# A decoder layer over four batches: one batch's feed-forward cut into pieces beside the next batch's attention quads

## The chip, the cores and the metric

The kernel runs on one core of one Trainium2 chip. The metric is the device time of one execution in microseconds (us); of three runs of the kernel before the median is 1673.23 us, from 1665.27 to 1674.05. TensorE is the matrix engine (PE in the profile, its weight loads PEld), VectorE is DVE, ScalarE is ACT, GpSimd is POOL, and SP is the engine that issues the transfers (DMA). Everything is float32.

## The reference, cut to what matters

Four batches (B = 4) of 1024 tokens (N) with 256 channels (C). The layer has three residual steps, each behind a layer norm:

```python
def _L0_attn_ref(x, wq, wk, wv, wo):        # 16 heads of 16 channels
    q, k, v = (_split_heads(x @ w.T, 16) for w in (wq, wk, wv))
    diff_sq = maximum(q_norm_sq + k_norm_sq - 2.0 * qk, 0.0)
    denom = maximum((1.0 - q_norm_sq) * (1.0 - k_norm_sq), 1e-06)
    distance = arccosh(maximum(1.0 + 2.0 * diff_sq / denom, 1.0))
    out = softmax(-distance, axis=-1) @ v
    return out @ wo.T
x = x + _L0_attn_ref(_layernorm(x), ...)
x = x + _L0_xattn_ref(_layernorm(x), ctx_768, ...)   # 16 heads over 77 context rows
x = x + _L0_ffn_ref(_layernorm(x), ...)   # one expert of 8 per batch, 256 -> 1024 -> 256, relu
```

The weight of a pair, exp(-arccosh(z)), is z - sqrt(z*z - 1). The expert of a batch is chosen from the mean of the normed tokens, so its weights W1, b1, W2, b2 can only be loaded when the third norm is there.

## The kernel before, in words

All engines run their own program, one `@block` function each; they meet on semaphores (`after(engine, name, n)` waits until the semaphore of that name has come to n). A batch goes through these stages, in TensorE's order (lines of the kernel before):

- **Front** (`front_transposes`, `front_project`, `front_turn`, `front_gmat`, L951 to L1013): the normed tokens, in eight tiles of 128 (T), are transposed and projected to q, k, v. ScalarE squares them (L443) and places them as features, 18 rows a head (L446, L447), VectorE adds up norms (`front_features`, L607 to L637) and scales the features (L635). Then 16 turns (L998, copied out by ScalarE at L454) put the features into the layouts `qT` and `kT`, and four G products (L1009, masked by VectorE at L642) prepare the linear part of the sum.
- **Quads** (`scores`, L1018, and `weigh`, L1031): 64 quads a batch; a quad is four heads x 128 keys x 512 queries. TensorE computes z - 1 for the four heads with 18 rows each, one in each row group of the array (L1027), into PSUM banks 0, 1 and a pair of 2 to 5. ScalarE squares head one (`square`, L464, two heads in every fourth quad), VectorE moves the others (L727, L729) and squares one (L734), GpSimd squares two (L360), ScalarE takes the root of all four (`take_root`, L472, two quads behind), and TensorE weighs v with it into PSUM bank 6 (L1042), in column groups, `LAG` = 3 quads behind its scores; `root` has `NBUF` = 4 buffers. Eight quads make a half (512 queries of a group of four heads). At the end of each, VectorE transposes the accumulator (`acc_out`, L651), and only then TensorE begins the next half with the G product (L1038). The reciprocal, the division (L659) and the transposition back (`back`, L668) follow in the next quads. The order of halves is group after group, both query halves of each.
- **Output projection** (`o_project`, L1048): eight tiles; each contracts four tiles of `oT`, one for each group of four heads, in which 16 of 32 rows of a head are used (`wo_pad` has zeros for the rest). VectorE adds the residual (L682) and takes the statistics of the norm (L562). All of it lies behind the last scores; three tiles go between the last weighings.
- **Cross-attention** (`x_scores` L1101, `x_turn` L1113, `x_weigh` L1125): eight tiles, against prepared matrices `Mb` and `Nb` loaded by SP at the batch's start. Under it the next batch's statistics are taken.
- **Third norm and the next front**: the next batch's transpositions and projections, the current batch's transpositions (L947), then the routing (L1158, L832 to L834), after which SP loads the expert's weights (L300 to L303).
- **Feed-forward**: hidden products (L1175, 16 of 128 x 512 results, two products each, four PSUM banks in turn; relu by ScalarE, L533), in whose loop the next batch's turns stand (`SIDE`), and eight tiles of y (L1191, eight products each; the addition by VectorE, L843), with the next batch's G products ahead of the first four.
- **Meeting** (`batch_end` L207, `all_meet` L275): every engine drains and signals, SP clears all semaphores of the batch, and all go on. The first three batches are one loop (`all_batches`, L201), the last is written out a second time.

At each batch's start a flag (`load_flag`) decides between the quads and a general branch, which these inputs do not take. SP's order in a batch: wait for the previous store, load `Mb` and `Nb`, load the next x (after `o_res`), load the expert's weights, store the result in two halves. GpSimd's order: its squares, the addition of `bo`, the presets of the next features (L351), the addition of b2 (L370).

Of the kernel before, what the change touches and what calls it, by code (L numbers as in the profile page):

```python
# [9 lines left out]
ALU = mybir.AluOpType  # L10
# [9 lines left out]
def decoder_layer(nc, x, ctx_in, wq, wk, wv, wo, Wq, Wk, Wv, Wo, bo, Wr, br, W1, b1, W2, b2, out):  # L20
# [10 lines left out]
    G = H // 4  # L31
    QW = 512
# [6 lines left out]
    LAST = NKEY - (PT - 1) * P  # L39

    ctx = ExitStack()
    with ctx:
        def sb(name, shape, dt=F32):
# [6 lines left out]
        woT = sb("woT", [P, G, C])  # L50
# [5 lines left out]
        x_raw = sb("x_raw", [P, T, C])  # L56
        x_res = sb("x_res", [P, T, C])
        xT = sb("xT", [P, CT, N])
        arena_a = sb("arena_a", [P, T * 2 * H * S])

        feat = arena_a[:, :].rearrange("p (w g t j s) -> p w g t j s", w=2, g=G, t=T, j=4)
        m_w = CT * NKEY
        Mb = arena_a[:, 0:m_w].rearrange("p (c k) -> p c k", c=CT)
        Nb = arena_a[:, m_w:m_w + PT * C].rearrange("p (i o) -> p i o", i=PT)
        pT = arena_a[:, m_w + PT * C:m_w + PT * C + 2 * PT * P].rearrange("p (b i q) -> p b i q", b=2, i=PT)
        v_aug = sb("v_aug", [P, T, H, S])

        NF = D + 2
        arena_b = sb("arena_b", [P, 2 * G * N])
        arena_s = sb("arena_s", [P, 7680])  # L70
        g_sums = arena_b[:, 0:G * N].rearrange("p (g n) -> p g n", g=G)
        kT = arena_s[:, 0:G * N].rearrange("p (g n) -> p g n", g=G)
        hT = arena_b[:, :].rearrange("p (f n) -> p f n", f=FT)
        oT = sb("oT", [P, G, N])
        qT = oT
        NBUF = 4
        LAG = 3
        arena_t = sb("arena_t", [P, NBUF * 4 * QW])
        x_hat = arena_t[:, NBUF * 4 * QW - T * C:].rearrange("p (t c) -> p t c", t=T)
        root = arena_t[:, :].rearrange("p (b j q) -> p b (j q)", b=NBUF, j=4)  # L80
        xT_next = arena_t[:, CT * FF + FT * C:CT * FF + FT * C + CT * N].rearrange("p (c n) -> p c n", c=CT)
        sq = arena_s[:, G * N:G * N + 2 * 2 * C].rearrange("p (b c) -> p b c", b=2)

# [5 lines left out]
        g_kT = arena_t[:, 7 * QW + 2 * S:7 * QW + 2 * S + P]  # L89

# [4 lines left out]
        w_nat = arena_b[:, 0:3 * CT * C].rearrange("p (w c i) -> p w c i", w=3, c=CT)  # L95
        wo_pad = arena_b[:, 2048:2048 + CT * G * P].rearrange("p (c g j s) -> p c g j s", c=CT, g=G, j=4)
        WqT = arena_b[:, 4096:4096 + HP * C].rearrange("p (h c) -> p h c", h=HP)
        ctxT = arena_b[0:CEH, 6144:6144 + 2 * B * NK].rearrange("p (c b k) -> p c b k", c=2, b=B)
        ctx_sb = arena_b[0:NK, 3072:3072 + B * CE].rearrange("p (b c) -> p b c", b=B)
        kx = arena_t[:, 0:HP * B * NK].rearrange("p (h b k) -> p h b k", h=HP, b=B)  # L100
        vx = arena_t[:, HP * B * NK:2 * HP * B * NK].rearrange("p (h b k) -> p h b k", h=HP, b=B)
        prob = arena_t[:, 0:3 * NKEY].rearrange("p (b k) -> p b k", b=3)
        W1_sb = arena_t[:, 0:CT * FF].rearrange("p (c f) -> p c f", c=CT)
        W2_sb = arena_t[:, CT * FF:CT * FF + FT * C].rearrange("p (f o) -> p f o", f=FT)
# [4 lines left out]
        rows_of = sb("rows_of", [P, QW // S, S])  # L109
        recip_den = sb("recip_den", [P, QW // S])  # L110
# [18 lines left out]
        n_stage = [oT[0:NK, :, :].rearrange("p g n -> p (g n)").rearrange("p (h o) -> p h o", h=H),  # L129
                   arena_s[0:NK, 0:H * C].rearrange("p (h o) -> p h o", h=H)]  # L130
        m_stage = arena_s[:, 0:B * NKEY].rearrange("p (b h k) -> p b h k", b=B, h=H)
        SETS = (("m", 0, 1), ("n", 0, 0), ("m", 1, 1), ("n", 1, 0), ("n", 2, 1), ("n", 3, 0))

        def stored_before(n, st):

            return sum(which == st for _, _, which in SETS[:n])

        PS = ctx.enter_context(nc.psum_tensor("PS", [P, 8, 512], F32))

        LAST_SUMS = G * QH - 1  # L140
        TH = T // 2

        def o_bank(t):

            return PS[:, 7 if t < TH or t % 2 else 5, 0:C]

        def tr_bank(i, t):

            return PS[:, t % 2 + (6 if i == 0 and t >= TH else 0), 0:C]

        def pair_bank(q):

            return 2 + 2 * (q % 2)

        def second_by_scalar(q):

            return q % 4 == 0

        def by_vector(q):

            return sum(not second_by_scalar(i) for i in range(q))
# [3 lines left out]

# [4 lines left out]

            scored=QUADS, squared=QUADS, z_second=by_vector(QUADS), z_pair=QUADS, z_sq_pair=QUADS, z_sq_second=by_vector(QUADS), rooted=QUADS, pv=QUADS,
            acc_out=G * QH, inverse=G * QH, shared=G * QH, o_ready=LAST_SUMS + 4,
            x_res_free=1, oproj=T, o_res=T,
# [6 lines left out]
            xs=2, rsc=1, route=1, w1_in=32, w2_in=32, b1_tr=1, b1_out=1, b2_added=1,  # L180
            h_prod=2 * FT, h_out=2 * FT, y=T, y_res=T,
            dve_step=100,
            batch_done=4,
# [3 lines left out]
                ("kv_weights", "weights", "setup", "ctx_tr", "ctx_out", "wtr", "wtr_out", "kvx", "kvx_out", "mn", "m_out", "n_out", "stored0", "stored1")}  # L187
        SETUP_STEPS = 15
        go, gone, stored = (ctx.enter_context(nc.semaphore("s_" + k)) for k in ("go", "gone", "stored"))
# [3 lines left out]
        first, last_sem = sem["x_in"].num, sem["batch_done"].num  # L193
        assert last_sem - first == len(sem) - 1

        def after(eng, name, n):

            assert 0 < n <= PER[name]
            eng.wait_ge(sem[name], n)

        def all_batches(eng, batch):  # L201

            with eng.Fori(0, B - 1) as b:
                batch(b, b + 1)
            batch(B - 1, None)
# [12 lines left out]
        def every_key_tile(eng, body):  # L218

# [5 lines left out]
        def load_flag(eng):  # L225

            return eng.value_load(fast_flag[0:1, 0:1], min_val=0, max_val=1)

        SIDE = {f: [("turn", 2 * f - 12), ("turn", 2 * f - 11)] for f in range(6, 14)}  # L230
        SIDE[0] = [("low", 0)]

        N_WEIGHT_DMAS = 1 + 3 + CT * G + 1 + 3

        block = ctx.enter_context(nc.Block())

        @block.sync
        def _(sp):
            def load_x(b):  # L240
                sp.dma_start(x_raw[:, :, :], x[bass.ds(b, 1)].rearrange("a (t p) c -> p (a t) c", p=P)
                             ).then_inc(sem["x_in"], 16)

# [7 lines left out]
            sp.wait_ge(once["setup"], 1)  # L251
            for c in range(CT):
                for g in range(G):
                    sp.dma_start(wo_pad[:, c, g, :, 0:D], wo[c * P:(c + 1) * P, g * 4 * D:(g + 1) * 4 * D]
                                 .rearrange("p (j d) -> p j d", j=4)).then_inc(once["weights"], 16)
# [19 lines left out]
            def all_meet():  # L275

                after(sp, "batch_done", 4)
                sp.sem_clear(range(first, last_sem + 1))
                sp.sem_inc(go, 1)
                sp.wait_ge(gone, 4)  # L280
                sp.sem_clear(go)
                sp.sem_clear(gone)
# [949 lines left out]
```

## Time and profile before

| | us |
|---|---|
| median of 3 runs | 1673.23 |
| lowest and highest run | 1665.27, 1674.05 |
| the profiled execution | 1657.86 |
| its span, first to last instruction | 1656.0 |

The profile is of one execution. Its page has the busy time of each engine, the chain that ended last, and the costliest groups of instructions with the idle time of their engine just before them; the trace behind it can be asked for a timeline (start, duration, engine, line, operation, out <- in, count, and in brackets the idle time before it and what released it) and for the busy time in stretches.
### The profile page before, as it was taken

The page shows a single profiled execution, that of the slowest core. Times are in us where ns is not written, and L with a number is a line of the kernel's source. Part 1 is how long each engine was busy: PE and PEld are TensorE (multiplying, and loading weights), DVE is VectorE, ACT ScalarE, POOL GpSimd, SP SyncE. Part 2 cuts the span into 40 slices and gives each one's busy share as a digit, 9 for nine tenths or more (in the row PEclk, how much of TensorE's full clock was granted, in tenths as well). Part 3 has the DMA queues.
Part 4 walks back from the last instruction along what each step waited for, and adds up shares of the span by engine and source line. Part 5 has one row for each costly group of instructions (what it writes and reads, how often), then busy time and mean ns, then how long its engine had stood idle before and what let it go on. Part 6 is the DMA issues. An engine that isn't in the chain of part 4 may idle for free.

```text
span 1656.0 us, 20465 instructions
## 1 busy us (share of the span) xinstructions
PE 1444.0 (87%) x7956; PEld 749.3 (45%) x7956; DVE 999.3 (60%) x1512; ACT 899.4 (54%) x1049; POOL 617.7 (37%) x299
## 2 busy tenths in 40 slices
PE   7778888899997888889998888889999888888968
PEld 5542111477573111267656111157757211136736
DVE  1246888676503888767521788867640488866610
ACT  3446999433422999722440899932351499962220
POOL 1105888300102888610100788820110488841010
PEclk9898999999997999999999899999999699999989
DMA  5601000000102000000102000000010200000010
GB/s 149 239 6 61 1 1 1 27 1 0 55 1 88 1 1 1 2 26 1 55 1 79 10 1 1 1 27 1 1 55 13 75 1 1 1 2 0 1 54 26
DMA packets 34070, 44.17 MB, mean 27 GB/s; under 512 B 5321, under 2 KB 30237, under 8 KB 33949
## 3 DMA queue, kind: packets, MB, share of 16 engines
q1 hardware_dynamic: 33949, 42.60, 7.8%
q8 instruction: 71, 1.16, 0.3%
q14 instruction: 50, 0.41, 0.1%
HBM read 28.31 MB, written 14.29 MB: 26 GB/s over the span
## 4 chain that ended last, share of the span: by engine, by line
PE 66%; ACT 15%; DVE 9%; issue 8%; DMA 2%; DVEq 0%; SPq 0%; ACTq 0%
PE PS L1027 10%; ACT arena_t L472 10%; PE PS L1042 9%; PE PS L1125 8%; PE PS L1175 7%; PE PS L1101 7%; PE PS L1191 7%; PE PS L966 3%; PE PS L1053 3%; PE PS L1038 2%; PE PS L1009 2%; PE PS L998 2%; PE PS L1113 2%; PE PS L974 1%; DVE arena_t L727 1%
## 5 line engine op out<-in xcount | busy, mean ns | idle before, releaser
L360 POOL TENSOR_TENSOR arena_t<-arena_t 128x1024 f32<-128x1024 f32 x256 | 559.1, 2188 | 420.8 <-DVE arena_t L729 419.0
L472 ACT ACTIVATE arena_t<-arena_t 128x2048 f32<-128x2048 f32 x256 | 487.0, 1904 | 0.9 <-POOL arena_t L360 0.9
L729 DVE TENSOR_SCALAR arena_t<-PS 128x1024 f32<-128x1024 f32 x256 | 310.9, 1214 | 58.3 <-PE PS L1027 58.3
L1027 PE MATMUL PS<-oT,arena_s 18*128 18x512 f32 x2048 | 310.1, 676 | 33.7 <-issue 17.6
L1042 PE MATMUL PS<-arena_t,v_aug 128*32 128x512 f32 x2048 | 279.1, 617 | 58.7 <-ACT arena_t L472 47.5
L464 ACT ACTIVATE arena_t<-PS 128x512 f32<-128x512 f32 (+1 forms) x256 | 179.2, 700 | 220.6 <-PE PS L1027 220.6
L1027 PEld LDWEIGHTS PS<-oT,arena_s 18*128 18x128 f32 x2048 | 84.2, 192 | 261.7 <-ACT arena_t L464 208.3
L727 DVE TENSOR_SCALAR arena_t<-PS 128x512 f32<-128x512 f32 x192 | 130.3, 678 | 79.1 <-PE PS L1027 79.1
L1042 PEld LDWEIGHTS PS<-arena_t,v_aug 128*32 128x32 f32 x2048 | 40.6, 109 | 266.6 <-ACT arena_t L472 206.7
L1101 PE MATMUL PS<-arena_a,xT 128*128 128x308 f32 x512 | 142.0, 431 | 11.5 <-DVE arena_t L808 11.5
L1125 PE MATMUL PS<-arena_a 128*128 128x256 f32 (+1 forms) x640 | 143.3, 380 | 1.9 <-ACT arena_a L502 1.9
L502 ACT ACTIVATE arena_a<-PS 128x512 f32<-128x512 f32 (+1 forms) x96 | 47.0, 524 | 176.0 <-PE PS L1113 174.8
L351 POOL MEMSET arena_a<- 128x128 f32 (+2 forms) x16 | 17.5, 1097 | 311.2 <-PE PS L1125 240.3
L734 DVE TENSOR_TENSOR arena_t<-arena_t 128x512 f32<-128x512 f32 x192 | 130.2, 678 | 0.0
L1125 PEld LDWEIGHTS PS<-arena_a 128*128 128x128 f32 (+1 forms) x640 | 119.4, 190 | 18.0 <-ACT arena_a L502 2.9
L1101 PEld LDWEIGHTS PS<-arena_a,xT 128*128 128x128 f32 x512 | 98.4, 193 | 47.2 <-issue 9.7
L1175 PE MATMUL PS<-xT,arena_t 128*128 128x512 f32 x256 | 116.7, 600 | 1.1 <-ACT b_sb L529 1.1
L1191 PE MATMUL PS<-arena_t,arena_b 128*128 128x256 f32 x512 | 112.7, 379 | 0.9 <-ACT arena_b L533 0.9
L1191 PEld LDWEIGHTS PS<-arena_t,arena_b 128*128 128x128 f32 x512 | 96.3, 190 | 14.2 <-issue 1.7
L843 DVE TENSOR_TENSOR x_res<-PS,x_res 128x256 f32<-128x256 f32 x32 | 13.6, 425 | 135.3 <-PE PS L1191 135.3
L803 DVE TENSOR_REDUCE pmax<-PS 128x16 f32<-128x1232 f32 x32 | 46.1, 1441 | 61.1 <-PE PS L1101 61.1
L533 ACT ACTIVATE arena_b<-PS,b_sb 128x512 f32<-128x512 f32 x64 | 44.0, 687 | 69.4 <-PE PS L1175 69.4
(109 smaller groups left out, 1376.6 us busy)
## 6 DMA issues: line engine op xcount, KB each, us to landing
arena_t<-in_L_ffn_W_dram SPq DMA_DIRECT2D x8, 1024.0 KB, 8.0
m_cols_dram<-arena_s SPq DMA_DIRECT2D x2, 2464.0 KB
arena_a<-m_cols_dram SPq DMA_DIRECT2D x4, 1232.0 KB, 6.4
arena_a<-n_rows_dram SPq DMA_DIRECT2D x4, 1152.0 KB, 8.3
x_raw<-in_x_dram SPq DMA_DIRECT2D x4, 1024.0 KB, 5.4
out_dram<-x_res SPq DMA_DIRECT2D x8, 512.0 KB, 2.8
n_rows_dram<-oT SPq DMA_DIRECT2D x3, 1232.0 KB
n_rows_dram<-arena_s SPq DMA_DIRECT2D x1, 1232.0 KB
```

What stands on the lines that cost most here:

```text
L360: pool.tensor_tensor(zt, zt, zt, ALU.mult).then_inc(sem["z_sq_pair"], 1)
L464: act.activation(root[:, q % NBUF, 0:n * QW], PS[:, 0:n, :].rearrange("p j q -> p (j q)"), ACT.Square, bias=1.0).then_inc(sem["squared"], 1)
L472: act.activation(root[:, q % NBUF, :], root[:, q % NBUF, :], ACT.Sqrt, bias=-1.0).then_inc(sem["rooted"], 1)
L727: dve.tensor_scalar(z_second, PS[:, 1, :], 0.0, 1.0, ALU.max, ALU.add).then_inc(sem["z_second"], 1)
L729: dve.tensor_scalar(root[:, q % NBUF, 2 * QW:4 * QW], PS[:, pair_bank(q):pair_bank(q) + 2, :].rearrange("p j q -> p (j q)"), 0.0, 1.0, ALU ...
L734: dve.tensor_tensor(z_second, z_second, z_second, ALU.mult).then_inc(sem["z_sq_second"], 1)
L1027: mm = pe.matmul(PS[:, bank, :], kT[j * S:j * S + NF, g, kt * P:(kt + 1) * P], qT[j * S:j * S + NF, g, qh * QW:(qh + 1) * QW], start=True, ...
L1042: mm = pe.matmul(acc[j * S:(j + 1) * S, :], v_aug[:, kt, 4 * g + j, :], root[:, q % NBUF, j * QW:(j + 1) * QW], start=False, stop=(kt == T ...
L1101: last = pe.matmul(PS[:, i, 0:4 * NK], xT[:, c, t * P:(t + 1) * P], Mb[:, c, 4 * i * NK:4 * (i + 1) * NK], start=(c == 0), stop=(c == CT - 1))
L1125: last = pe.matmul(PS[:, 6 + t % 2, 0:C], pT[0:n, t % 2, k, :], Nb[0:n, k, :], start=(k == 0), stop=(k == PT - 1))
L1175: last = pe.matmul(PS[:, f % 4, :], W1_sb[:, c, ft * P:(ft + 1) * P], xT[:, c, half * 512:(half + 1) * 512], start=(c == 0), stop=(c == CT ...
L1191: last = pe.matmul(PS[:, 4 + t % 2, 0:C], hT[:, f, t * P:(t + 1) * P], W2_sb[:, f, :], start=(f == 0), stop=(f == FT - 1))
```

## The change

The loop over three batches and the meetings go: four batches are written out one after another, and every semaphore counts on (`after` takes the batch's number b and adds b times the count of a batch). The feed-forward of batch b - 1 is done beside the quads of batch b: one hidden product (half of a result) in each of quads 2 to 33 behind the scores and ahead of the weighing, all through PSUM bank 7, and a quarter of a y tile (two products) in quads 34 to 41, 46 to 49 and 54 to 61; y tiles 5 to 7 come after the quads. Only the last batch has its feed-forward by itself. The relu of every second hidden result goes to VectorE, the others stay on ScalarE. The order of halves becomes all groups of the first query half, then all of the second; so the first four output projections (quads 42 to 45), their norm and their transpositions (quads 50 to 53) lie beside the quads too, and the first scores of the cross-attention follow the last scores directly. `share` and `back` put two groups into one tile (16 rows each where zeros were), so that a projection contracts two tiles, not four. `LAG` is 4 and `NBUF` 5. The next batch's turns and G products follow its projections and have nothing beside them. b2 is added by GpSimd tile by tile beside quads 9 to 23, odd ones. SP loads `Mb` and `Nb` once the front's norms are there, stores batch b - 1 after its y, then loads x of b + 1 into the other of two x buffers.

```diff
-        NBUF = 4
-        LAG = 3
+        NBUF = 5
+        LAG = 4
+        RLAG = 2
...
+        BIAS_AT = 1
+        HIDDEN_AT = 2
+        Y_AT = (34, 38, 46, 54, 58)
+        O_AT = 42
+        TURN_AT = 50
+        YQ = len(Y_AT)
...
-        def after(eng, name, n):
+        def after(eng, name, n, b):
             assert 0 < n <= PER[name]
-            eng.wait_ge(sem[name], n)
+            eng.wait_ge(sem[name], PER[name] * b + n)
...
-        def batch_end(eng):
-            eng.drain().then_inc(sem["batch_done"], 1)
-            eng.wait_ge(go, 1)
-            eng.sem_inc(gone, 1)
...
+            for b in range(B):
+                after(sp, "norm", T, b)
+                if b:
+                    after(sp, "xo", T, b - 1)
+                sp.dma_start(Mb, ...)
...
+                if b:
+                    store_out(b - 1)
+                    sp.wait_ge(stored, 32 * b)
+                if b + 1 < B:
+                    load_x(b + 1)
+                after(sp, "route", 1, b)
...
+                def share(i):
+                    g = i % G
+                    after(dve, "inverse", i + 1, b)
+                    dve.tensor_tensor(pair_rows[:, :, (g % 2) * D:(g % 2 + 1) * D], rows_of[:, :, 0:D],
+                                      recip_den[:, :, None].to_broadcast([P, QW // S, D]), ALU.mult
+                                      ).then_inc(sem["shared"], 1)
...
+                def beside(q):                      # VectorE
+                    s, y = hidden_slot(q), y_slot(q)
+                    if b and s is not None and s % 4 == 3:
+                        hidden_out(b - 1, s // 2, PS[:, 7, :])
+                    if b and y is not None and y[1] == 3:
+                        y_residual(b - 1, y[0])
+                    if O_AT <= q < O_AT + TH:
+                        o_residual(q - O_AT)
...
+            def hidden_beside(b, s):                # TensorE
+                if s % 2 == 0:
+                    f = s // 2
+                    if f == 0:
+                        after(pe, "b1_out", 1, b)
+                    elif f % 2:
+                        after(pe, "h_act", (f + 1) // 2, b)
+                    else:
+                        after(pe, "h_dve", f // 2, b)
+                hidden_part(b, s, PS[:, 7, :])
...
+            def y_part(b, t, part, place):
+                for f in (2 * part, 2 * part + 1):
+                    last = pe.matmul(place, hT[:, f, t * P:(t + 1) * P], W2_sb[:, f, :],
+                                     start=(f == 0), stop=(f == FT - 1))
...
                 def scores(q):
-                    g, qh, kt = q // (QH * T), q // T % QH, q % T
+                    g, qh, kt = q // T % G, q // (T * G), q % T
...
-                    for g in range(G):
-                        last = pe.matmul(o_bank(t), oT[:, g, t * P:(t + 1) * P], woT[:, g, :],
-                                         start=(g == 0), stop=(g == G - 1))
+                    for g in range(GP):
+                        last = pe.matmul(o_place(t), qT[:, 2 * g, t * P:(t + 1) * P], woT[:, g, :],
+                                         start=(g == 0), stop=(g == GP - 1))
...
+                    for q in range(QUADS + LAG):
+                        if q < QUADS:
+                            scores(q)
+                            beside(q)
+                        if q >= LAG:
+                            weigh(q - LAG)
...
+                x_scores(0)
+                if b:
+                    after(pe, "y_res", YQ, b - 1)
+                for t in range(TH, T):
+                    o_project(t)
+                if b:
+                    for t in range(YQ, T):
+                        after(pe, "o_res", t, b)
+                        for part in range(4):
+                            y_part(b - 1, t, part, y_place(t, False))
+                x_scores(1)
...
+                if b + 1 < B:
+                    front_project(b + 1, range(3, T))
+                    front_turns(b + 1)
+                    front_gmat(b + 1)
```

## Rows read from the trace of the kernel before

**Rows 1.** The page's first part: busy time, share of the span, instructions.

```profile
PE 1444.0 (87%) x7956; PEld 749.3 (45%) x7956; DVE 999.3 (60%) x1512; ACT 899.4 (54%) x1049; POOL 617.7 (37%) x299
```

**Rows 2.** Windows: stretch, its length, busy time per engine, PEclk, DMA share, GB/s.

```profile
130.70:310.80 180.10, 154.88 (x1064) 37.57 (x1064) 147.56 (x194) 156.31 (x128) 139.78 (x64) 0.97 0.05 15
310.80:411.10 100.30, 90.66 (x424) 71.95 (x425) 69.19 (x114) 27.41 (x45) 4.51 (x1) 1.00 0.04 11
438.70:474.00 35.30, 34.82 (x129) 18.70 (x129) 10.24 (x11) 18.39 (x34) 2.46 (x1) 1.00 0.00 1
474.00:510.30 36.30, 35.01 (x192) 31.39 (x192) 4.56 (x12) 0.59 (x1) 0.00 (x0) 1.00 0.04 15
510.30:516.20 5.90, 0.02 (x4) 0.03 (x4) 0.00 (x0) 0.00 (x0) 0.00 (x0) 0.64 0.42 120
516.20:698.50 182.30, 157.09 (x1064) 38.04 (x1064) 147.55 (x194) 156.31 (x128) 139.76 (x64) 0.96 0.04 14
698.50:800.40 101.90, 92.13 (x428) 72.98 (x425) 69.30 (x114) 27.41 (x45) 4.51 (x1) 0.98 0.03 11
1288.80:1291.30 2.50, 0.00 (x0) 0.00 (x0) 0.03 (x1) 0.00 (x0) 0.00 (x0) 1.00 0.58 206
1291.30:1478.00 186.70, 162.63 (x1065) 38.77 (x1065) 147.73 (x194) 156.59 (x128) 139.80 (x64) 0.93 0.04 15
```

**Rows 3.** Timeline of one quad of the second batch.

```profile
539.79 0.68 DVE L734 TENSOR_TENSOR arena_t<-arena_t 128x512 f32<-128x512 f32 x1
...
540.35 0.59 ACT L464 ACTIVATE arena_t<-PS 128x512 f32<-128x512 f32 x1
540.39 0.68 DVE L727 TENSOR_SCALAR arena_t<-PS 128x512 f32<-128x512 f32 x1
...
540.50 1.07 PE L1042 MATMUL PS<-arena_t,v_aug 128*32 128x512 f32 x8 [0.23 <-ACT arena_t L472]
540.83 1.90 ACT L472 ACTIVATE arena_t<-arena_t 128x2048 f32<-128x2048 f32 x1
541.00 1.22 DVE L729 TENSOR_SCALAR arena_t<-PS 128x1024 f32<-128x1024 f32 x1
```

**Rows 4.** Timeline of TensorE at a change of half, first batch.

```profile
205.46 1.12 PE L1038 MATMUL PS<-oT,Gm 128*128 128x512 f32 x2 [0.89 <-DVE rows_of L651]
206.52 1.06 PE L1042 MATMUL PS<-arena_t,v_aug 128*32 128x512 f32 x8
207.51 1.14 PE L1027 MATMUL PS<-oT,arena_s 18*128 18x512 f32 x8
208.59 1.06 PE L1042 MATMUL PS<-arena_t,v_aug 128*32 128x512 f32 x8
```

**Rows 5.** Timeline of TensorE from the first front's last projection to the first scores.

```profile
100.63 1.03 PE L974 MATMUL PS<-wqkvT,arena_t 128*128 128x256 f32 x4
...
109.59 6.12 PE L998 MATMUL PS<-ident,arena_a 128*128 128x128 f32 x32 [6.46 <-DVE arena_a L635]
...
121.39 7.38 PE L1009 MATMUL PS<-v_aug,arena_a 128*128 128x128 f32 x64 [0.29 <-ACT arena_s L454]
130.66 0.71 PE L1027 MATMUL PS<-oT,arena_s 18*128 18x512 f32 x4 [1.89 <-issue]
```

**Rows 6.** Line 1175, last batch, 1600 to 1620: ns min/median/max, first and last start.

```profile
L1175 PE MATMUL PS<-xT,arena_t x48: 592/592/593, 1599.8 to 1619.9; 128*128 128x512 f32 x48
```

**Rows 7.** Timeline of TensorE at the tail of the second batch's quads.

```profile
688.70 1.07 PE L1042 MATMUL PS<-arena_t,v_aug 128*32 128x512 f32 x8 [0.23 <-ACT arena_t L472]
689.70 1.99 PE L1053 MATMUL PS<-woT,oT 128*128 128x256 f32 x8
691.62 1.07 PE L1042 MATMUL PS<-arena_t,v_aug 128*32 128x512 f32 x8
```

**Rows 8.** The page's costliest groups: busy, mean ns of one, idle before.

```profile
L843 DVE TENSOR_TENSOR x_res<-PS,x_res 128x256 f32<-128x256 f32 x32 | 13.6, 425 | 135.3 <-PE PS L1191 135.3
...
L533 ACT ACTIVATE arena_b<-PS,b_sb 128x512 f32<-128x512 f32 x64 | 44.0, 687 | 69.4 <-PE PS L1175 69.4
```

**Rows 9.** Windows of 10 us in the fourth batch's first quads, columns as in rows 2.

```profile
1310.00:1320.00 10.00, 10.00 (x48) 1.64 (x40) 5.62 (x8) 5.95 (x7) 5.30 (x3) 0.50 0.00 0
```

More of the change, by code:

```diff
@@ L379, in _, with front_std @@
+                if b + 1 < B:
+                    front(b + 1)
+            front(0)
+            for b in range(B):
+                batch(b)
+            for t in range(T):
+                add_b2(B - 1, t)
         @block.scalar
         def _(act):
-            def front_std():
-                after(act, "f_stats", 1)
+            def front_std(b):
+                after(act, "f_stats", 1, b)
                 act.activation(std[:, 1, :, 0], meanvar[:, 1, :, 1], ACT.Sqrt, bias=EPS).then_inc(sem["f_std"], 1)
@@ new lines, in front_turns @@
+            def front_turns(b):
+                after(pe, "nlow", 1, b)
+                pe.transpose(PS[0:1, 6, 0:P], norm_low[:, :], ident[:, :]).then_inc(sem["nlowT"], 1)
+                after(pe, "qk_out", T, b)
+                after(pe, "flag", 1, b)
+                for n, (w, g, half) in enumerate(TURNS):
+                    if n % (2 * G) == 0:
+                        after(pe, "scaled", w + 1, b)
+                    if n == 1 and b:
+                        after(pe, "route", 1, b - 1)
+                    if n >= 2:
+                        after(pe, "qk_ready", n - 1, b)
+                    for i in range(T // 2):
+                        last = pe.transpose(PS[:, 6 + n % 2, i * P:(i + 1) * P],
+                                            feat[:, w, g, half * T // 2 + i].rearrange("p j s -> p (j s)"), ident[:, :])
+                    last.then_inc(sem["turned"], 1)
@@ new lines, in batch @@
+                quads_read()
+                after(pe, "xt", TH, b)
+                after(pe, "mn_in", 48, b)
+                x_scores(0)
+                if b:
+                    after(pe, "y_res", YQ, b - 1)
+                for t in range(TH, T):
+                    o_project(t)
+                if b:
+                    for t in range(YQ, T):
+                        after(pe, "o_res", t, b)
+                        for part in range(4):
+                            y_part(b - 1, t, part, y_place(t, False))
@@ new lines, in _ @@
+            front_transposes(0)
+            front_project(0, range(T))
+            front_turns(0)
+            front_gmat(0)
+            for b in range(B):
+                batch(b)
+            bias_turn(B - 1)
+            after(pe, "b1_out", 1, B - 1)
+            for f in range(2 * FT):
+                if f >= 4:
+                    after(pe, "h_dve" if f % 2 else "h_act", (f - 4) // 2 + 1, B - 1)
+                for c in range(CT):
+                    hidden_part(B - 1, 2 * f + c, PS[:, f % 4, :])
@@ L1208 @@
+            hidden_done(B - 1)
+            for t in range(T):
+                if t >= 2:
+                    after(pe, "y_res", t - 1, B - 1)
+                for part in range(4):
+                    y_part(B - 1, t, part, y_place(t, True))
 _INS = ['x', 'ctx_768', 'L0_attn_wq', 'L0_attn_wk', 'L0_attn_wv', 'L0_attn_wo', 'L0_xattn_Wq', 'L0_xattn_Wk',
```

991 lines of the change are left out of this document (511 added, 480 removed).

## The prediction

> **What bounds the kernel now.** I read the page's first part first: TensorE is busy 87% of the span, VectorE 60%, ScalarE 54%, GpSimd 37% [rows 1]. An average of this kind mixes stages with different limits, so I cut the span where a line has its first or last instruction and asked for the busy time of each stretch [rows 2]. The reader is to see four kinds. In the quads (180.10, 182.30, the third batch like the second, 186.70 us) ScalarE is busy 156.3 and TensorE 155 to 163, nearly level. The rest of both attentions takes 100.30 and 101.90, TensorE busy about 91. The feed-forward, 35.30 and 36.30, has TensorE at 34.82 and 35.01 while ScalarE works 18.39 and 0.59; under it lie the next batch's turns and G products. In the meetings (5.90 twice, 2.50) nobody works.
>
> Then one quad on a timeline [rows 3]: ScalarE's square, 0.59, and root, 1.90, follow one another without a gap, and TensorE waits for the root before it weighs. ScalarE ends last there. TensorE alone needs 0.99 from a weighing to the next score and 1.08 from there to the weighing [rows 4], 2.06 to 2.07 a quad. At each change of half it waits 0.89 until VectorE has transposed the accumulator, and then the G product takes 1.06 to the next weighing [rows 4]. TensorE's own work in a batch's quads is thus 64 x 2.06 + 8 x 1.06 = 131.8 + 8.5 = 140.3 us of 182.30. **About 42 us are free there, some of it ramp and tail**, and that decides the case: what is to be put beside the quads is TensorE work, and more than that.
>
> **Removed from the path.** In three batches the feed-forward's stretches and the meetings go: 3 x (35.30 + 36.30) + 2 x 5.90 + 2.50 = 229.1 us [rows 2]. The last batch's feed-forward stays; its relus are shared by ScalarE and VectorE, but TensorE bounds it, so nothing changes.
>
> **What loses its cover.** The next batch's norms, scaling, 16 turns and 4 G products now stand alone, as they do ahead of the first batch, and that is the row to price them by [rows 5]: the last projection starts at 100.63 and takes 1.03; TensorE then idles until 109.59 (6.46 of it for VectorE's scaling) and turns; the G products start at 121.39 and take 7.38; the first score is at 130.66, with a meeting in between that goes. From 101.66 to 130.66 are 29.0; without the meeting I take 28.5. Three times: **+85.5**.
>
> **What the pieces cost in the quads of batches 2 to 4.** Added are 32 hidden pieces (a product of 512 columns each), 20 pieces of y and 4 projections (two products of 256 columns each): 56 of one size. Two rows give its price. Streaming alone, 48 instructions of the last hidden stage start between 1599.8 and 1619.9, 0.428 apart, and a product of 512 is two of them: 0.86 [rows 6]. Between a batch's last weighings, one projection, eight instructions of half the columns, takes from 689.70 to 691.62 [rows 7]: 1.92, where 4 x 0.428 are 1.71, so 0.21 is lost on the way in and out; and the G product between two weighings takes 1.06 [rows 4]. I take 1.06, as it is measured in the place in question. Four transposed tiles come in too, two products each at 2 x 0.115 (64 instructions in 7.38) [rows 5] and 0.2 for the change: 2 us. The sum is 140.3 + 56 x 1.06 + 2 = 201.7.
>
> The Trainium skill, TensorEngine Tiling (Array Packing), Key Properties, has a rule that speaks against the change: changing the tiling mode, as opposed to the tile, drains the TensorE. Scores use row groups, the weighing column groups, a piece the whole array; by that rule each piece pays a drain of its own, and by the streaming row alone 56 pieces would cost 48.2 instead of 59.4, 34 us less over three batches.
>
> On top come **waits**. All hidden pieces go through one bank, so at every second piece TensorE stands until ScalarE or VectorE has read it, and behind the piece stand the weighing and the next scores. From the end of scores(q), VectorE does 0.68 + 1.22 + 0.68 [rows 3], in half its cases the division of a half's rows (0.42, as for another addition of 256 columns [rows 8]), then the bank, 0.69 (what ScalarE takes for the same read) [rows 8]: 3.3 or 3.7 us. The next piece could start after 1.06 + 0.99 + 1.07 = 3.12. ScalarE does 0.59 + 1.90 + 0.69 = 3.2. So 0.2 and 0.6 on one side, 0.1 on the other, 4 us for the stage; y's additions (0.42) fit; the four projections put 0.85 a quad on VectorE for 2 us more: 6. The ramp leaves TensorE idle 2, the last two roots and weighing 2.4. Nor is the clock free: at 1310 to 1320 it is at 1.2 GHz (0.50) with TensorE 10.00 busy [rows 9], after the meeting; I allow 6 us of it, which cost 3. Sum **215**, three times, less 182.3, 182.3 and 186.7: **+93.7**.
>
> The first batch's quads get the 4 projections and transposed tiles (+3.7) but lose the three projections of 1.92 that stretch today's tail (-5.8): **-2**.
>
> The other engines have room under 215: ScalarE 156.3 + 8 x 0.69 + 4 short copies, 163; VectorE 147.6 + 8 x 0.69 + 5 x 0.42 + 4 x 0.85 + the norms, 161; GpSimd 139.8 + eight parts of b2 between squares (4.5 in all; its one operation for bo is 4.51 [rows 2]). SP's queue, all costed at nothing: M and N are loaded a whole front earlier than they are needed; W1, b1, b2 and W2 have the new front's 28.5 as cover; the store of the previous batch waits for its last y, some 20 us into the cross-attention, the load of x for that store, and the statistics that want x come half way, 40 us later. If that last cover were gone, VectorE would wait some 10 us a batch. The fifth buffer costs a quad without weighing, counted in the ramp.
>
> **Between the quads and the front.** Today five of eight projections lie there, 9.6 us; then four of half the size, 0.96 each, so -5.8, and four of eight tiles are already turned, -1.8: **-8** for the first batch. Batches 2 to 4 get three tiles of y, 24 products of 256 columns, 10.3: +3 for the three together, **+3**, the cover for the norm's latency included (four scores, projections and y stand ahead of the transpositions now).
>
> **The sum.** -229.1 + 85.5 + 93.7 - 2 - 8 + 3 = **-57 us**. The profiled execution took 1657.9 around its span of 1656.0, 0.9% under the median of the runs, 1673.23; by it the changed kernel takes 1601. I take the same 57 from the median: **1616**.
>
> **Rivals.**
> A. Pieces cost only their streaming and nothing waits. For it: 0.428; and TensorE waits for ScalarE in nearly every quad. Against: 1.06 and 1.92 between weighings. The quads take 198, 17 less each: 1565. Chance 0.12.
> B. The hand-overs wait three times as long (18 a stage, not 6), since what VectorE's queue slips stays in it: +36, 1652. For: VectorE needs 3.3 to 3.7 in the quads that hand over, more than 3.1. Against: on average it needs 2.5. Chance 0.17.
> C. Slower than before, by the clock. TensorE idles 6.46 us in the new front and the first quads are scattered; today ScalarE hides half of what a slow TensorE costs, but with pieces TensorE is the bound, and a us at 1.2 GHz costs a half. In the fourth batch the clock was low although TensorE was fully busy [rows 9]. From 44 us at the lower level in each of the three stages on, the whole gain is gone; with 66 it is 3 x 30 more: 1706. Against: the first two batches' quads have means of 0.97 and 0.96 [rows 2]. By the Trainium skill, TensorE: Matmul & The Clock Gate, part 1, activity releases the lower level, which speaks against it too. Chance 0.09.
> D. The uncovered chain and the dearer pieces together just eat the gain: within 0.5% of 1673 or a little above. Chance 0.07.
> That the general branch is taken would need another flag, and its computation is untouched.
>
> **How the numbers follow.** The forecast has 0.55. Faster by over 0.5% (below 1665; about what a measurement of this kernel can tell from no change): forecast, A and B, 0.84. Within 0.5%: 0.06, D. Slower: C and the rest of D, 0.10. The range runs from just above A's 1565 past B's 1652 to the edge of D: 1570 to 1664, and leaves out C, D and part of A.
>
> **What would show it.** Quads of batches 2 to 4 of some 215 us from first score to last weighing, TensorE busy over 93%; 3.1 us a quad with a piece; under 7 us a stage of waits for the hidden outputs; 28 to 29 from the last projection to the first score; no meeting; 92 after the quads in the first batch. Wrong: quads under 200 (pieces cheaper) or over 225 (waits, clock), a front over 32, the clock at 0.50 for more than 15 us at a time.

## The result: slower by 3%, where faster by 3% was forecast

The changed kernel takes **1719.62 us** (median of 4 runs, 1718.58 to 1721.86), the kernel before 1671.77 beside it (4 runs, 1665.27 to 1674.05): a ratio of 1.0303, 95% interval 1.0268 to 1.0339. The profiled execution's span is 1716.8, against 1656.0 before, and TensorE's mean granted clock is 0.908.

The page's first part of the kernel after, and its line of the granted clock in 40 slices:

```profile
PE 1529.5 (89%) x7824; PEld 738.2 (43%) x7824; DVE 1067.9 (62%) x1528; ACT 891.8 (52%) x1016; POOL 619.8 (36%) x326
...
PEclk9898776579998899999988999999988999999989
```

TensorE's share has risen as was hoped. What strikes is slices 5 to 8: tenths of 7, 7, 6, 5 in the first batch's quads, where nothing but four projections and four transposed tiles was added. So the stages, as windows (stretch, length, busy time of PE, PEld, DVE, ACT, POOL, then the granted clock, DMA share, GB/s), cut as in [rows 2]:

```profile
127.60:359.60 232.00, 209.29 (x1065) 45.38 (x1064) 163.05 (x202) 159.60 (x133) 139.34 (x64) 0.71 0.00 1
359.60:459.30 99.70, 88.92 (x394) 70.08 (x395) 68.05 (x104) 25.71 (x40) 4.50 (x1) 0.93 0.00 1
485.60:513.30 27.70, 19.51 (x136) 15.78 (x135) 10.03 (x14) 10.50 (x19) 0.00 (x0) 0.88 0.27 92
513.30:750.40 237.10, 217.69 (x1210) 62.65 (x1209) 170.77 (x215) 166.10 (x142) 145.15 (x72) 0.93 0.01 3
750.40:852.90 102.50, 95.92 (x442) 76.95 (x443) 67.39 (x106) 25.80 (x40) 4.52 (x1) 0.98 0.05 16
907.60:1142.50 234.90, 215.53 (x1210) 63.06 (x1209) 170.86 (x215) 166.10 (x142) 145.12 (x72) 0.93 0.01 3
1300.20:1535.10 234.90, 215.53 (x1210) 63.06 (x1209) 170.85 (x215) 166.10 (x142) 145.12 (x72) 0.93 0.01 3
```

The front (27.70) and the stretch behind the quads (99.70, 102.50) are near what was said. **All of the miss lies in the quads**: 232.00 for the first batch against 178, and 237.10, 234.90, 234.90 against 215: 54 and 62 us. The span is 118 over the sum of the forecast (+60.8 for -57), and these are 116 of it. The first batch has no pieces, so pieces can't be the cause; what it has in common with the others is the order of the quads.

A wait in the first batch's quads, on the timeline (start, length, engine, line, what it does, idle before and releaser):

```profile
166.25 2.27 POOL L355 TENSOR_TENSOR arena_t<-arena_t 128x1024 f32<-128x1024 f32 x1 [2.13 <-DVE arena_t L754]
166.69 2.12 DVE L667 TENSOR_TENSOR pair_rows<-rows_of,recip_den 128x256 f32<-128x256 f32 x1
168.73 0.68 DVE L752 TENSOR_SCALAR arena_t<-PS 128x512 f32<-128x512 f32 x1
169.51 1.60 PE L1110 MATMUL PS<-kq 18*128 18x512 f32 x8 [2.16 <-issue]
171.04 1.94 PE L1124 MATMUL PS<-arena_t,v_aug 128*32 128x512 f32 x8
```

L667 is the division of a half's rows (`share`), 256 columns. It takes **2.12 us**. It starts 0.44 after GpSimd's squaring and ends at 168.81, just behind the squaring's 168.52; TensorE has stood for 2.16. In the kernel before the same operation stands at a quad where it starts ahead of the squaring:

```profile
167.52 0.42 DVE L659 TENSOR_TENSOR rows_of<-rows_of,recip_den 128x256 f32<-128x256 f32 x1
...
167.68 2.00 POOL L360 TENSOR_TENSOR arena_t<-arena_t 128x1024 f32<-128x1024 f32 x1 [0.56 <-DVE arena_t L729]
```

0.42 us, and the squaring behind it is not slower than usual. Over the whole execution, the division's own row (ns min/median/max, first and last start) of the kernel before:

```profile
L659 DVE TENSOR_TENSOR rows_of<-rows_of,recip_den x32: 415/415/426, 167.5 to 1481.1; 128x256 f32<-128x256 f32 x32
```

and of the kernel after:

```profile
L667 DVE TENSOR_TENSOR pair_rows<-rows_of,recip_den x32: 424/2115/2118, 166.7 to 1538.2; 128x256 f32<-128x256 f32 x32
```

Seven of each batch's eight halves are divided inside the quads: 28 divisions, 1.7 longer each, 48 us of VectorE. All 32 together went from about 13.3 to 60.9, which bears that count out. The Trainium skill has the rule for it (SBUF — State Buffer, "Who interferes with whom"): VectorE and GpSimd share a pair of ports as an exclusive lock; a VectorE instruction with two inputs in SBUF contends with a GpSimd instruction that reads SBUF, and "Issue order, not op shape, decides who blocks." The traces of this case agree: 0.42 when it is issued 0.16 ahead of the squaring, 2.12 when it comes 0.44 behind.

**Why it moved.** The edit that I passed over is LAG from 3 to 4, which the fifth buffer allows. It puts `share` from the quads with q % 8 = 4 to those with q % 8 = 5. In the former ScalarE takes the second head's square, so VectorE goes straight from its move of the pair of heads to the division, as GpSimd, which that move releases, only starts. In the latter VectorE has the square of the second head between, and by then GpSimd holds the shared ports.

**And the clock.** After the wait, windows of 8 us in the kernel after:

```profile
164.00:172.00 8.00, 5.84 (x44) 1.17 (x40) 7.63 (x9) 5.53 (x6) 3.77 (x3) 0.88 0.00 1
172.00:180.00 8.00, 8.00 (x40) 1.44 (x32) 3.85 (x5) 5.42 (x5) 5.06 (x3) 0.50 0.01 2
180.00:188.00 8.00, 8.00 (x36) 1.44 (x32) 5.07 (x7) 5.02 (x5) 4.54 (x2) 0.50 0.00 1
188.00:196.00 8.00, 8.00 (x38) 1.70 (x34) 3.77 (x7) 4.56 (x5) 4.17 (x2) 0.63 0.00 0
```

TensorE is busy 8.00 of 8 at 1.2 GHz (0.50), and gets through 40 instructions where 60 are done at 2.4 GHz (same window in the kernel of the first experiment, below). The wait is 2 us, what follows it here lasts some 20. Not every such wait is followed by so much: batches 2 to 4 have seven late divisions each too, and their quads keep a mean clock of 0.93 where the first batch's have 0.71.

### The profile page after: what moved, and what is told of

It is laid out like the page before. It is cut to its first block, busy times and chain, and to the rows that moved or that the text cites. A ratio compares the mean times of both kernels' runs of the same rounds, so it can differ in the third digit from the quotient of the medians.

```text
span 1716.8 us, 20105 instructions
## 1 busy us (share of the span) xinstructions
PE 1529.5 (89%) x7824; PEld 738.2 (43%) x7824; DVE 1067.9 (62%) x1528; ACT 891.8 (52%) x1016; POOL 619.8 (36%) x326
## 4 chain that ended last, share of the span: by engine, by line
PE 71%; DVE 15%; ACT 6%; issue 5%; DMA 2%; POOL 1%; DVEq 0%; SPq 0%; ACTq 0%; POOLq 0%
PE PS L1110 14%; PE PS L1124 12%; PE PS L1200 8%; PE PS L1176 7%; PE PS L1061 7%; PE PS L1084 6%; PE PS L1015 3%; DVE arena_t L754 3%; DVE pair_rows L667 2%; DVE arena_t L752 2%; PE PS L1120 2%; PE PS L1038 2%; PE PS L1048 2%; PE PS L1188 2%; DVE arena_t L759 1%
## 5 line engine op out<-in xcount | busy, mean ns | idle before, releaser
L1110 PE MATMUL PS<-kq 18*128 18x512 f32 x2048 | 333.9, 725 | 28.1 <-issue 16.8
L1110 PEld LDWEIGHTS PS<-kq 18*128 18x128 f32 x2048 | 89.5, 204 | 281.1 <-issue 222.3
L1061 PE MATMUL PS<-xT,arena_w 128*128 128x512 f32 x256 | 151.0, 694 | 20.3 <-DVE arena_a L644 19.0
L1176 PE MATMUL PS<-arena_m,xT 128*128 128x308 f32 x512 | 147.3, 443 | 11.3 <-issue 11.0
L1200 PE MATMUL PS<-arena_m,arena_a 128*128 128x256 f32 (+1 forms) x640 | 143.3, 380 | 1.9 <-ACT arena_a L519 1.9
L1084 PE MATMUL PS<-arena_w,arena_a 128*128 128x256 f32 x512 | 131.1, 400 | 13.2 <-DVE x L651 5.3
L1200 PEld LDWEIGHTS PS<-arena_m,arena_a 128*128 128x128 f32 (+1 forms) x640 | 119.4, 190 | 18.1 <-ACT arena_a L519 2.9
L1084 PEld LDWEIGHTS PS<-arena_w,arena_a 128*128 128x128 f32 x512 | 93.5, 193 | 73.3 <-issue 40.6
L1176 PEld LDWEIGHTS PS<-arena_m,xT 128*128 128x128 f32 x512 | 101.7, 200 | 51.4 <-issue 20.5
L1038 PE MATMUL PS<-ident,arena_a 128*128 128x128 f32 x256 | 45.8, 331 | 27.3 <-DVE arena_a L630 25.1
```

The lines of the kernel that those rows point to most:

```text
L1061: mm = pe.matmul(bank, W1_sb[:, c, ft * P:(ft + 1) * P], xT[:, c, half * 512:(half + 1) * 512], start=(c == 0), stop=(c == CT - 1))
L1084: last = pe.matmul(place, hT[:, f, t * P:(t + 1) * P], W2_sb[:, f, :], start=(f == 0), stop=(f == FT - 1))
L1110: mm = pe.matmul(PS[:, bank, :], kT[j * S:j * S + NF, g, kt * P:(kt + 1) * P], qT[j * S:j * S + NF, g, qh * QW:(qh + 1) * QW], start=True, ...
L1176: last = pe.matmul(PS[:, i, 0:4 * NK], xT[:, c, t * P:(t + 1) * P], Mb[:, c, 4 * i * NK:4 * (i + 1) * NK], start=(c == 0), stop=(c == CT - 1))
L1200: last = pe.matmul(PS[:, 6 + t % 2, 0:C], pT[0:n, t % 2, k, :], Nb[0:n, k, :], start=(k == 0), stop=(k == PT - 1))
```

## The experiments

**The division back at its old quad.** The kernel after, with the reciprocal directly behind the transposition of the accumulator and the division one quad earlier; the transposition back comes one quad earlier with it (its large form takes 0.70 at either place). Everything else of the change stays.

```diff
-if 0 <= i < LAST_SUMS and at < 4:
-    if at < 3:
-        (acc_out, recip, share)[at](i)
+if 0 <= i < LAST_SUMS and at < 3:
+    if at == 0:
+        acc_out(i)
+        recip(i)
+    elif at == 1:
+        share(i)
     elif i % 2:
         back(i)
```

> The changed kernel, with VectorE's reciprocal directly behind the accumulator's transposition and the division (share) one quad earlier, in a quad whose second head ScalarE squares (q % 8 = 4), so that it starts before GpSimd's squaring of that quad. Theory L (the division has two inputs in SBUF, is locked out by GpSimd's squaring where it stands now and takes 2.12 instead of 0.42 us; TensorE then stands 2 us, 7 times a batch, and the clock falls after it): the division takes 0.4, the first batch's quads fall from 232 to about 180, the others from 235 to 237 to about 217, the kernel to about 1612. Rival R (the clock falls because the scattered start and the pieces' changes of layout leave TensorE short of work): the clock's low stretches stay and the kernel stays above 1700.

Measured: 1610.27 us (1607.92 to 1614.71) beside 1671.25, ratio 0.9656 (0.9602 to 0.971). Its division:

```profile
L667 DVE TENSOR_TENSOR pair_rows<-rows_of,recip_den x32: 407/410/817, 163.9 to 1426.3; 128x256 f32<-128x256 f32 x32
```

and its quads, batch by batch, with the window 172 to 180 of above:

```profile
128.80:312.50 183.70, 159.98 (x1065) 38.52 (x1064) 149.99 (x202) 156.95 (x133) 139.86 (x64) 0.93 0.00 1
464.80:681.80 217.00, 207.89 (x1210) 61.28 (x1209) 160.03 (x215) 165.80 (x142) 145.59 (x72) 0.97 0.01 3
838.80:1050.60 211.80, 201.66 (x1210) 59.94 (x1209) 159.77 (x215) 165.58 (x142) 145.58 (x72) 1.00 0.01 4
1207.80:1423.20 215.40, 206.30 (x1210) 60.96 (x1209) 159.94 (x215) 165.81 (x142) 145.61 (x72) 0.98 0.01 3
172.00:180.00 8.00, 7.36 (x60) 1.56 (x56) 7.08 (x10) 8.00 (x7) 7.52 (x5) 1.00 0.00 1
```

The whole loss goes with the division's place. The quads fall from 938.9 to 827.9 in sum, 111.0 us, and the span by 110.7 (to 1606.1). Of the 111.0, TensorE's busy time of the same number of instructions is 82.2 (49.31, 9.80, 13.87 and 9.23), so the slower clock; 28.8 are more idling. In the first batch busy time fell by 49.3 and the length by 48.3, while the idling is about level (22.7 and 23.7): the loss shows there wholly as slower products. (A slow TensorE also hides waits of VectorE, so these are shares of where the time was seen, not prices of two separate causes.) Batches 2 to 4 give back 20.1, 23.1 and 19.5, about 12 of each being the divisions themselves. The forecast's 1616 is 0.4% from this kernel's time.

**LAG back to 3**, five buffers kept.

```diff
-LAG = 4
+LAG = 3
```

> The changed kernel with LAG = 3 as before, NBUF still 5; nothing else. With it the division falls back into quads with q % 8 = 4. L: the same gain as from the share moved by hand, within 10 us, so 1605 to 1630. R: no gain, 1710 to 1725. If the fifth quad of lag is worth something by itself, this one is slower than the kernel with LAG 4 and the division moved.

Measured: 1613.42 us (1609.38 to 1617.74), ratio 0.9658 (0.9605 to 0.9711); the division takes 415/416/425 ns. The same gain by another edit, with the place of the division in common. Whether LAG 4 itself brings anything can't be told: 1610 and 1613 lie within each other's runs.

**The lock alone, in the kernel before.** Its division is put a quad later, and the transposition back with it; nothing else of the change is in it.

```diff
-if 0 <= i < LAST_SUMS and at < 4:
-    (acc_out, recip, share, back)[at](i)
+if 0 <= i < LAST_SUMS and at in (0, 1, 3, 4):
+    {0: acc_out, 1: recip, 3: share, 4: back}[at](i)
```

> The kernel before, with the division and the transposition back each one quad later (q % 8 = 5 and 6), nothing else. L: every division takes 2.1 instead of 0.42; 7 x 4 x 1.7 = 48 us from the waits alone, and since TensorE then idles as in the first batch of the changed kernel (232 for 180), up to 200: between 1705 and 1870, with stretches at half clock inside the quads. R: no change, 1665 to 1680.

Measured, one run: 1745.33 us, +74 on 1671.25. Its division:

```profile
L659 DVE TENSOR_TENSOR rows_of<-rows_of,recip_den x32: 424/2116/2118, 171.9 to 1568.5; 128x256 f32<-128x256 f32 x32
```

The four stages of quads are 199.10, 200.80, 206.70 and 204.30, 79.5 over [rows 2] in sum (the third batch taken as 182.3), with clocks of 0.92, 0.91, 0.87 and 0.89. The lock needs no pieces and no fifth buffer. It costs 31.5 less here than the 111 us above, and that is hardly the pieces' doing: 29.3 of it lies in the first batch, which has none in either kernel (19.0 here, 48.3 above). What the traces show there is a shorter wait and fewer low stretches. The first batch's quads, the window of its first late division (171.9 to 174.0), and TensorE behind it:

```profile
131.50:330.60 199.10, 164.66 (x1064) 39.27 (x1064) 159.58 (x194) 157.50 (x128) 139.04 (x64) 0.92 0.04 14
171.00:179.00 8.00, 5.84 (x48) 1.47 (x48) 8.00 (x10) 6.30 (x6) 4.80 (x3) 1.00 0.01 2
174.71 1.14 PE L1027 MATMUL PS<-oT,arena_s 18*128 18x512 f32 x8 [1.22 <-issue]
```

The same division leaves TensorE idle for 1.22 here, not 2.16, and the clock stays at 1.00.

**Idle products against the clock.** The kernel after, with two products of 512 columns, read by nobody, ahead of the scores of quads 14, 22, 30 and 38 of the first batch. The divisions stay late.

```diff
+def filler(n):
+    for _ in range(n):
+        pe.matmul(PS[:, 7, :], Gm[:, 0, :], qT[:, 0, 0:QW], start=True, stop=True)
...
 if q < QUADS:
+    if b == 0 and q in (14, 22, 30, 38):
+        filler(2)
     scores(q)
```

> The changed kernel with the division left where it is locked out, and two idle products of 512 columns (their result is read by nobody) on TensorE ahead of the scores of quads 14, 22, 30 and 38 of the first batch alone, that is in four of its seven waits. Theory W (the waits of 2 us are the cause, and the fall of the clock follows TensorE's idling in them): VectorE's division still takes 2.12, but the low stretches behind those four waits vanish or shrink, and the first batch's quads fall from 232 to about 200. Theory P (the clock falls for another reason, such as the order of halves): no change, 232 or a little more.

Measured, one run: 1692.44 us beside 1672.8. Three windows (the first batch's quads, the place of the wait shown above, and a later one without idle products), then a third unfilled wait and its window:

```profile
128.60:324.60 196.00, 170.43 (x1081) 41.42 (x1080) 161.34 (x202) 158.34 (x133) 139.15 (x64) 0.92 0.00 1
172.00:180.00 8.00, 7.37 (x60) 1.65 (x56) 7.28 (x10) 8.00 (x8) 7.79 (x4) 1.00 0.02 4
268.00:276.00 8.00, 8.00 (x36) 1.44 (x32) 6.85 (x8) 5.22 (x4) 4.36 (x3) 0.50 0.00 1
315.80 1.14 PE L1110 MATMUL PS<-kq 18*128 18x512 f32 x8 [2.16 <-issue]
315.00:323.00 8.00, 5.12 (x40) 1.07 (x40) 4.76 (x7) 5.93 (x5) 4.54 (x2) 1.00 0.00 1
```

The stage is 196.00 instead of 232.00 though every division still takes 2.1 us (424/2115/2117), and behind one unfilled wait the clock is at 0.50 again. So the 36 us were the idling's effect on the clock, not VectorE's time. But behind the last unfilled wait, as long as the one shown above (2.16), the clock stays at 1.00: the waits bring the low stretches about, and not each of them does. What decides it is open. The kernel gains only 26 (span 1690.6), because the other three batches' quads, untouched, took 237.0, 238.2 and 241.4, 9.7 longer in sum. Their clocks were 0.93, 0.92 and 0.91 where all three had 0.93; why is open.

**Another wait.** In the kernel of the first experiment, the four tiles of the norm of the x half that run beside quads stand two by two in front of VectorE's moves. Its row in that stretch, and what TensorE does behind it:

```profile
L584 DVE TENSOR_SCALAR arena_w<-x,meanvar,rstd x4: 399/1088/1978, 258.1 to 261.6; 128x256 f32<-128x256 f32 x4
```

```profile
264.25 1.89 PE L1113 MATMUL PS<-kq 18*128 18x512 f32 x8 [3.49 <-DVE arena_t L752]
```

The same operation takes 0.40 twice, 1.78 and 1.98, and TensorE stands for 3.49. The tiles are spread over four quads, each directly behind the move of the pair of heads, where GpSimd has not begun, and ScalarE takes the second head there.

```diff
 def second_by_scalar(q):
-    return q % 4 == 0
+    return q % 4 == 0 or q in (O_AT + TH + 3, O_AT + TH + 4, O_AT + TH + 5)
...
-if O_AT + TH + 1 <= q < O_AT + TH + 3:
-    for t in range(TH // 2):
-        norm_tile(xb, "xhat", 0, (q - O_AT - TH - 1) * (TH // 2) + t)
...
+if O_AT + TH + 2 <= q < O_AT + TH + 6:
+    norm_tile(xb, "xhat", 0, q - O_AT - TH - 2)
```

> The kernel with the division moved, and the four norm tiles beside the quads taken one a quad (48 to 51), each directly behind VectorE's move of two heads, ScalarE squaring the second head in quads 49 to 51 too, so that nothing of VectorE stands between. If the norm tiles are locked out by GpSimd as well (now 0.40, 1.98, 1.98 and shorter), each takes 0.4 to 0.5, TensorE's wait of 3.5 us at quad 49 of the first batch and the low clock after it go: 3 to 10 us less than with the division alone, 1600 to 1607. If they only wait in VectorE's own queue, no change beyond 2 us.

Measured: 1605.76 us (1603.24 to 1606.45), ratio 0.9624 (0.9559 to 0.9689), the longest tile now 801 ns. The first batch's quads went from 183.70 to 175.8 (127.9 to 303.7); by medians the kernel gains 4.5 us of 1610, and the profiled spans differ by 2.0 (1606.1, 1604.1), at the edge of what can be told.

**The ramps.** These are the first quads of a batch, where TensorE has scores but no weighing yet. On top of the last kernel, 6 idle products ahead of each front's turns and one behind the scores of quads 0 and 1 (0 to 3 in the first batch); nobody reads them.

```diff
+for _ in range(6):
+    pe.matmul(PS[:, 0, :], wqkvT[:, 0, 0:P], xT_next[:, 0, 0:QW], start=True, stop=True)
 after(pe, "qk_out", T, b)
...
     scores(q)
+    if q == 0:
+        after(pe, "g_ready", G, b)
+    if q < 2 or b == 0 and q < 4:
+        filler(1)
```

> The last one with idle products that nobody reads: six ahead of each front's turns, where TensorE waits 6 us for VectorE, and one each behind the scores of quads 0 and 1 (0 to 3 in the first batch). If the low clock at the quads' start comes from TensorE's idling in the front and in the ramp, the stretches at 0.50 behind 468 and 1212 and the slow first turns go: 8 to 15 us less than without them. If TensorE's products there are what it needs anyway, or the fillers delay it, no gain: within 3 us.

Measured: **1583.23 us** (1582.61 to 1583.72), ratio 0.9494 (0.943 to 0.9558), mean clock 0.982 after 0.956. 22.5 us less where 8 to 15 were expected. Two of its stages of quads:

```profile
126.50:299.00 172.50, 153.82 (x1073) 37.72 (x1072) 143.91 (x196) 157.66 (x133) 138.83 (x64) 1.00 0.00 1
451.80:663.10 211.30, 203.42 (x1214) 60.32 (x1213) 153.61 (x209) 166.88 (x142) 144.72 (x72) 1.00 0.01 4
```

1.00 throughout, and 211.30 is the price of quads with pieces when the clock takes nothing.

**Is the overlap worth it?** The kernel of the first experiment, with each batch's feed-forward by itself between the next batch's G products and its quads, instead of in pieces beside them.

```diff
 def hidden_slot(q):
-    return q - HIDDEN_AT if HIDDEN_AT <= q < HIDDEN_AT + 4 * FT else None
+    return None
...
+if b:
+    after(pe, "g_ready", G, b)
+    bias_turn(b - 1)
+    after(pe, "b1_out", 1, b - 1)
+    for f in range(2 * FT):
+        ...
+            hidden_part(b - 1, 2 * f + c, PS[:, f % 4, :])
+    hidden_done(b - 1)
+    for t in range(T):
+        ...
+            y_part(b - 1, t, part, y_place(t, True))
 fast = load_flag(pe, b)
```

> The kernel with the division moved (no fillers), but every batch's feed-forward by itself, between the next batch's G products and its quads, in the form of the last batch's (four banks for the hidden products, two for y), and nothing of it beside the quads. It tells what the pieces' place is worth. By my terms: 32 x 0.86 + 64 x 0.43 + 3 = 58 us come in, the quads of batches 2 to 4 fall from 212 to 217 to about 184, and the three y tiles (10) leave the stretch behind the quads: +17 a batch, +51, so about 1661. If pieces beside the quads were as dear as by themselves plus their waits, 1610 to 1620; if TensorE had so much room that they cost nothing, +45 a batch, about 1745.

Measured: a median of 1669.86 us in 10 runs (1666.47 to 1699.18) beside 1671.49, ratio 1.0039 (0.9992 to 1.0086): no difference that can be told, and 9 more than the 1661 expected. Its feed-forward and the quads behind it:

```profile
464.10:522.20 58.10, 55.64 (x196) 36.38 (x196) 9.41 (x16) 5.51 (x8) 0.00 (x0) 1.00 0.03 10
522.20:706.50 184.30, 160.95 (x1065) 38.77 (x1065) 149.94 (x201) 156.99 (x133) 139.96 (x64) 0.93 0.03 9
```

58.10 + 184.30 = 242.4 by itself, 217.00 beside, 25 us in this batch (part of which goes back in the three tiles of y that then lie behind the quads), and 60 between the whole kernels (1669.86 to 1610.27). Part of the 60 may be the clock's: 0.943 in the profiled execution here, 0.959 with the pieces. With the feed-forward alone and its old cover gone, the rest of the change gains nothing that can be told.

**The lock elsewhere.** In the kernel of the ramps, GpSimd's addition of bo (4.51 us, from 317.29) holds the shared ports as VectorE scales a softmax tile. Its scalings:

```profile
L830 DVE TENSOR_TENSOR arena_t<-arena_t,pinv x32: 1441/1441/3183, 319.9 to 1490.9; 128x1232 f32<-128x1232 f32 x32
```

The addition is held back until the first tile is scaled:

```diff
 after(pool, "xhat", T, b)
+after(pool, "xnorm", 1, b)
```

> The kernel with fillers, with GpSimd's addition of bo held until the first softmax tile is scaled. In the first batch that scaling (two inputs in SBUF) took 3.18 instead of 1.44 us beside it, and TensorE waited 4.3. If that is the same lock-out, all 32 scalings take 1.44 and the kernel gains 2 to 5 us: 1578 to 1582. If not, no change.

```profile
L831 DVE TENSOR_TENSOR arena_t<-arena_t,pinv x32: 1441/1442/1444, 320.0 to 1490.9; 128x1232 f32<-128x1232 f32 x32
```

The 3.18 is gone, and TensorE's wait for that scaling fell from 4.29 to 2.55. The time, 1582.38 us (1580.8 to 1584.3, ratio 0.9485, 0.9417 to 0.9553), can't be told from 1583.23: the 2 to 5 us expected did not come. The lock is confirmed, its price here is not; part of the wait came back at once, as the next tile's scores took 6.22 for 5.32.

## Why the prediction was wrong

- **Removed and uncovered stretches** (-229.1, +85.5): right. No meeting is left, and the front is 27.70 against 28.5.
- **A piece's price** (1.06, a quad with one 3.1): right. TensorE's timeline in the second batch of the kernel after:

```profile
541.81 1.14 PE L1110 MATMUL PS<-kq 18*128 18x512 f32 x8
542.92 1.13 PE L1061 MATMUL PS<-xT,arena_w 128*128 128x512 f32 x2
543.98 1.07 PE L1124 MATMUL PS<-arena_t,v_aug 128*32 128x512 f32 x8
544.97 0.71 PE L1110 MATMUL PS<-kq 18*128 18x512 f32 x4
```

  From piece to weighing 1.06, 0.2 more than the 0.86 of streaming, and from score to score 3.16. Rival A, streaming alone, falls. By the Trainium skill, TensorEngine Tiling (Array Packing), Key Properties, a change of mode drains TensorE. The trace agrees with its 0.2.
- **Between quads and front**: 99.70 for 92 in the first batch (its window's clock is 0.93; I had taken the level of before), 102.50 and 103.00 for 102.9. The "+3" for three batches was not its own sum: 10.3 - 8 is 2.3 a batch, 7 in all, and the cover that took it down to 3 had no row. That it came out near is luck.
- **Waits in the quads, the step that failed.** I priced the division at 0.42 in "half its cases" from another addition [rows 8], and wrote "the fifth buffer costs a quad without weighing, counted in the ramp". Both took an operation's time to be its own, wherever it stands. It measured 2.12 one quad later, and 28 of these with what they did to the clock are 111 us. The first batch's "-2" missed for the same reason: I listed what it gains and loses in work, and not that its order changes too. Its work was off as well: at 1.06 a projection, + 2 for the tiles, the addition is 6.2 and not 3.7, and with the division back the stage is 183.70, 3.6 over before. Two of the signs named beforehand came: quads over 225, and a clock at 0.50 for more than 15 us at a time.
- **The clock**: I gave it 3 us a stage. It took most of the 111 (82.2 by TensorE's busy time). Rival C had the sign and the mechanism's second half, but its place, the new front and the ramp, was not where it happened: behind the divisions. Its warning from [rows 9] was sound, and the argument against it, that activity releases the lower level, did not hold for 24 us from 172 on, at 0.50 and 0.63 with TensorE fully busy. By the Trainium skill, TensorE: Matmul & The Clock Gate, part 1, activity releases the lower level. For this kernel the measurement decides, and it was not released for that long.
- **The rest of the sum held**: with the division at its old place the quads with pieces take 217.00, 211.80 and 215.40 for 215, and the kernel 1610 for 1616. The closeness of the total is in part luck: the first batch's quads are 5.7 over their 178, and against the prediction's other figure, 1601 from the profiled execution, this kernel's profiled execution (1607.92) is 7 over, not 6 under.
- **Rival B** (hand-overs wait three times as long, 1652) didn't happen: with 211.30 at full clock there is no room for 18 a stage.

Two things stay open: how much of the 111 us the divisions would cost with a clock that never falls, which was tried in the first batch alone, and why a wait of the same length is followed by a long low stretch in one place and by none in another.

## What to carry to other kernels

Before shifting a pipeline by a slot, list which VectorE operations with two SBUF inputs now meet GpSimd's long ones, and in what order they are issued; a group whose minimum and maximum lie far apart (0.42 and 2.12) shows it, where its mean only looks dear. Don't price a wait of TensorE by its length alone. Seven late divisions, 1.7 us longer each, cost 48 us in the first batch here and some 20 in each later one, so ask for the granted clock in the windows behind them. Place such operations directly behind what releases GpSimd. Where a wait can't be removed, idle products in it are cheap: four pairs of them took 36 us from one stage, and those in the fronts and ramps 22.5 from the kernel.

## What the runs showed of the hardware

- VectorE and GpSimd on the shared ports: 0.42 to 2.12 (division), 1.44 to 3.18 (scaling, beside bo), and for the norm's tile, whose one large input and output lie in SBUF, 0.40 to 1.98, at most 0.80 once it stood directly behind the move of the pair of heads.
- TensorE's clock went to 1.2 GHz behind an idle time of 2.16 us among quads that are otherwise nearly full, and stayed near there for some 20 us though TensorE was busy 8.00 of every 8; with idle products ahead of the scores behind the wait, the same window was at 1.00 with 60 instructions instead of 40. Behind other waits it didn't fall: 2.16 us at 315.8 in the kernel with idle products, and 1.22 us at 174.7 in the kernel before with the division late, left it at 1.00.
- A wait priced by itself misleads: in the first batch seven divisions, 1.7 longer each and 12 us together, cost 48 us of time; in batches 2 to 4 the same twelve cost 20.1, 23.1 and 19.5.
